# Drives of the state-space units written two at a time by GpSimd, and VectorE's first numerator two units later

**Profile.** How to read it: one execution, slowest core, us unless ns; L and a number is a source line. 1 busy time by engine, 2 the same in 40 slices (tenths; PEclk the granted TensorE clock), 3 DMA queues, 4 the chain that set the end, 5 groups by cost and what they waited for, 6 DMA issues and landing times.

```text
span 4261.3 us, 30394 instructions
## 1 busy us (share of the span) xinstructions
PE 3613.3 (85%) x8338; PEld 1490.2 (35%) x8338; DVE 3385.4 (79%) x2275; ACT 2967.3 (70%) x2105; POOL 2728.4 (64%) x1319
## 2 busy tenths in 40 slices
PE   5888888889688888888968888888896888888888
PEld 2333333335233333234523333323452333333344
DVE  6999997278699998727879999872787999987287
ACT  6999974065699997406479999740747999973074
POOL 4999987041499997604149999760415999975041
PEclk8999999989799999998979999999897999998889
DMA  2222321000122231100012223200001222320000
GB/s 66 85 99 94 119 69 31 0 8 1 60 94 89 99 119 68 28 0 8 1 60 97 93 92 124 75 16 0 8 4 66 94 94 94 114 89 1 0 8 8
DMA packets 67283, 242.54 MB, mean 57 GB/s; under 512 B 9125, under 2 KB 9945, under 8 KB 65849
## 3 DMA queue, kind: packets, MB, share of 16 engines
q1 hardware_dynamic: 67096, 240.41, 17.0%
HBM read 230.42 MB, written 9.96 MB: 56 GB/s over the span
## 4 chain that ended last, share of the span: by engine, by line
PE 43%; DVE 37%; issue 13%; ACT 4%; DVEq 1%; PEldq 0%; ACTq 0%; POOL 0%; POOLq 0%; SPq 0%; DMA 0%; PEld 0%
PE PS L1192 42%; DVE ARENA L937 24%; DVE ARENA L915 3%; DVE PS L862 2%; DVE ARENA L1149 1%; ACT ARENA L732 1%; DVE ARENA L830 1%; DVE ARENA L922 1%; PE PS L1413 1%; ACT ARENA L644 0%; PEldq L324 0%; ACT ARENA L633 0%; DVE ARENA L1135 0%; ACTq L324 0%; DVEq L933 0%
## 5 line engine op out<-in xcount | busy, mean ns | idle before, releaser
L1192 PE MATMUL PS<-ARENA,IDENT 128*128 128x512 f32 x3872 | 1873.9, 624 | 371.6 <-DVE ARENA L937 201.2
L464 POOL TENSOR_TENSOR ARENA<-ARENA 128x1024 f32<-128x1024 f32 x768 | 1789.5, 2368 | 122.0 <-DVE ARENA L922 89.3
L937 DVE TENSOR_TENSOR_SCAN ARENA<-PS,ARENA 128x1024 f32<-128x1024 f32 x768 | 1706.1, 2270 | 102.4 <-ACT PS L623 93.0
L1192 PE MATMUL PS<-ARENA 96*96 96x512 f32 (+7 forms) x3168 | 1289.3, 566 | 102.3 <-DVE ARENA L830 41.9
L1192 PEld LDWEIGHTS PS<-ARENA,IDENT 128*128 128x128 f32 x3872 | 706.3, 194 | 1536.7 <-DVE ARENA L937 629.4
L1192 PEld LDWEIGHTS PS<-ARENA 128*128 128x128 f32 (+4 forms) x3168 | 562.2, 183 | 812.3 <-issue 671.0
L644 ACT ACTIVATE ARENA<-ARENA,GCOL,A 128x2048 f32<-128x2048 f32 x384 | 783.4, 2087 | 2.4
L426 POOL TENSOR_TENSOR ARENA<-ARENA 128x1024 f32<-128x1024 f32 (+1 forms) x168 | 408.6, 2432 | 389.6 <-ACT ARENA L556 375.9
L633 ACT ACTIVATE ARENA<-ARENA 128x1024 f32<-128x1024 f32 x192 | 385.4, 2007 | 0.0
L780 ACT ACTIVATE ARENA<-ARENA,A 128x4608 f32<-128x4608 f32 x48 | 197.8, 4137 | 141.2 <-PE PS L1192 141.0
L505 ACT ACTIVATE GV<-GV,EPS 96x2 f32<-96x2 f32 x17 | 5.0, 295 | 354.9 <-DVE GV L823 354.9
(11 more groups left out here) (153 smaller groups left out, 2649.6 us busy)
## 6 DMA issues: line engine op xcount, KB each, us to landing
ARENA<-bc_rows SPq DMA_DIRECT2D x288, 512.0 KB, 3.7
STREAM<-bc_rows SPq DMA_DIRECT2D x96, 512.0 KB, 3.5
z_rows<-ARENA SPq DMA_DIRECT2D x12, 512.0 KB, 2.6
ARENA<-z_rows SPq DMA_DIRECT2D x12, 512.0 KB, 7.5
ARENA<-in_w SPq DMA_DIRECT2D x8, 576.0 KB, 5.5
ARENA<-in_ke SPq DMA_DIRECT2D x4, 1008.0 KB, 9.8
ARENA<-in_x SPq DMA_DIRECT2D x5, 768.0 KB, 5.2
STREAM<-in_x SPq DMA_DIRECT2D x4, 768.0 KB, 12.8
```

Source lines behind the costliest of these rows:

```text
L464: nc.gpsimd.tensor_tensor(slot, slot, by, ALU.mult).then_inc(drive_ready, 1)
L937: v.tensor_tensor_scan(w, a, w, 0.0, ALU.mult, ALU.add).then_inc(h_ready, 1)
L1192: return nc.tensor.matmul(to, w, x, start=start, stop=stop)
```

**Old kernel.**

| What | Value |
|---|---|
| time, median of 3 runs | 4266.89 us (4261.12 to 4267.83) |
| profiled execution: time, span | 4263.15 us, 4261.3 us |
| granted TensorE clock, mean | 0.934 of full speed |
| TensorE busy | 3613.3 us, 85% |
| VectorE busy | 3385.4 us, 79% |
| ScalarE busy | 2967.3 us, 70% |
| GpSimd busy | 2728.4 us, 64% |
| drives, GpSimd, 768 of 2368 ns | 1789.5 us |
| scans, VectorE, 768 of 2270 ns | 1706.1 us |
| weights, ScalarE, 384 of 2087 ns | 783.4 us |

**Reference program.**

```python
dt = softplus(dt @ W_dt + b_dt)
log_dA = einsum('bld,dn->bldn', dt, -exp(A_log))
dB_u = einsum('bld,bln->bldn', dt, B_mat) * u[..., None]
decay = exp(cumsum(log_dA, axis=1))
h = decay * cumsum(dB_u / (decay + 1e-12), axis=1)
y = einsum('bldn,bln->bld', h, C_mat) + u * D_param
```

**Patch.** Where the numerator of the next unit is GpSimd's, the drives k = 0, 1 are one instruction over two slots of the ring, and so are k = 2, 3; the numerator is broadcast over the two, and the semaphore goes up by 2 when the pair is done. GpSimd's own numerator then follows the first pair. Where the next numerator is VectorE's, the four drives stay single. VectorE's numerators are those of units 13, 15, ... 47 instead of 11, 13, ... 47.

```diff
-ON_VECTOR = range(11, UNITS, 2)
+ON_VECTOR = range(13, UNITS, 2)
...
                 for u in range(UNITS):
                     num = NUM[:, u % 2, :]
-                    for k in range(4):
-                        slot = RING[:, (4 * u + k) % SLOTS, :]
+                    single = u + 1 in ON_VECTOR
+                    for k in range(4) if single else (0, 2):
+                        at, n = (4 * u + k) % SLOTS, 1 if single else 2
+                        slots = RING[:, at:at + n, :]
                         if k % 2 == 0:
                             pool.wait_ge(weight_ready, b * (UNITS * 2) + (2 * u + k // 2 + 1))
                         if k == 0:
...
                         if k == 2:
                             pool.wait_ge(num_turned, b * UNITS + (u + 1))
                         by = num if k < 2 else NUMT[:, u % 2, :]
-                        nc.gpsimd.tensor_tensor(slot, slot, by, ALU.mult).then_inc(drive_ready, 1)
-                        if k == 1 and u + 1 < UNITS and u + 1 not in ON_VECTOR:
+                        nc.gpsimd.tensor_tensor(slots, slots, by.unsqueeze(1).to_broadcast([128, n, T]),
+                                                ALU.mult).then_inc(drive_ready, n)
+                        if k == 0 and u + 1 < UNITS and not single:
                             numerator(u + 1)
```

**After the run.** About level: a run takes 0.28% less time than it did.

The changed kernel takes 4252.66 us (median of 7 runs, 4251.39 to 4253.87), the kernel before beside it 4265.55 us (7 runs, 4261.12 to 4267.83). The ratio is 0.9972, with a 95% interval of 0.9962 to 0.9982, or 0.28% faster.

A forecast was written before the change was run, and what follows sets the result against it. The prediction took a cycle between ScalarE's decays and VectorE's scans to set the state-space pace, with GpSimd off it. One numerator less on VectorE per image gave 4266.9 - 3.1 = 4263.8 us, pairs adding nothing; range 4256 to 4272 us.

The forecast's parts named there:

- GpSimd off the cycle: State-space stage: a ScalarE-VectorE cycle of decays and scans sets the pace without GpSimd, so pairs bring nothing by themselves.
- a microsecond saved is a microsecond of the kernel: Whole kernel: the state-space saving was taken in full off the kernel time, 4266.9 - 3.1 = 4263.8 us.
- One numerator less on VectorE: Unit 11 of each image: its numerator leaves VectorE, worth about 0.78 us an image, 3.1 us in all.
- each drive is there for its scan: Odd units: unit 11's third drive is ready about when its scans want it, later units' 2 to 3 us early.
- The later landing of the pairs: GpSimd's paired drives: the first drive of two lands 2.3 us later; no new wait of the scans was counted.
- the start of an instruction: GpSimd's drives: pairs give back one instruction start for each two drives, put at 0.1 us.
- The rival: GpSimd's paired, broadcast drive 0.2 us slower than two singles: about 4279 us; chance 0.09 for slower by over 0.2%.

**Why the prediction was wrong.**

**The main cause.** 4263.8 us were forecast, from 4266.9, by the later start alone; measured were 4252.7 us against 4265.6. The pairs made the kernel faster, which the prediction had worth nothing. With the pairs of drives alone it took 4252.5 us against 4263.9 us of the kernel before beside it, the whole of the gain; with the later start of VectorE's numerators alone it took 4266.6 us. The pairs gain because VectorE's numerator is held while a GpSimd drive is under way, so a shorter stretch of drives lets VectorE go on sooner.

**The step that failed: GpSimd off the cycle.** The prediction saw that GpSimd waited 1.2 to 1.5 us for VectorE's numerators and took it to have slack, so that a faster GpSimd brings nothing. But that wait was of GpSimd's own making. VectorE's numerator, which reads two tensors from SBUF, is held while a drive is under way on GpSimd, and ends 1.08 us behind it: where the six drives ended at 454.70 us it ended at 455.78 us, though it had begun at 454.40. Two single drives made one are 0.15 us faster. The six drives ahead of the numerator take 13.80 instead of 13.95 us in the mean, and the cycle through them and ScalarE, of two pairs of units, takes 44.50 instead of 44.61 us in the median. The pairs also bring GpSimd to VectorE's first numerator in time: in three of four images that one took about 1.75 us before and 1.20 us with the pairs alone. With the pairs alone the 48 state-space units of an image are 5.8 us shorter over the four images. The test was one more product of 0.3 us on GpSimd, 72 times: inside the stretch of six drives the kernel took 4265.5 us and the cycle 44.73 us, ahead of the wait for the turned numerator 4253.1 us and 44.48 us. GpSimd has slack in one place and none in the other. The sign was in the rows of before: VectorE's numerator took 1.50 us in one place and 1.21 us in another. The prediction quoted both rows and read only their starts.

**The step that was mis-sized: a microsecond saved is a microsecond of the kernel.** The units with both parts are 8.8 us shorter, the kernel is 12.9 us faster. From the first scan of one image to that of the next it takes near 1058.0 or near 1061.4 us, and what comes behind the units makes up the difference. The kernel before had both lengths in its profile, the changed one only the short. With 1.1 us of serial work added to each image of the changed kernel it took 4254.1 us, with 2.2 us added 4266.6 us: the first 1.1 us cost 0.4 us an image, the second 3.1 us. So much of the gain comes in steps of about 3.4 us an image, and the changed kernel stays at the short length with 1.1 us an image added. Why there are two lengths is not shown. The granted clock in one stretch of 40 us was 0.79 of full speed before and 0.87 after, but it was 0.83 both with the pairs alone, at the short length, and with the 2.2 us added, at the long one; no run set the clock by itself. Which length an image gets was not predictable from the profile of before.

**One numerator less on VectorE, 3.1 us.** The later start brought nothing in either setting. With single drives GpSimd's lead ran out: its six drives ended at 232.50 us, and the numerator that began at 230.82 us was held until it had taken 2.77 us. The prediction had checked that each drive is there for its scan, not that GpSimd is idle for the numerator. With the pairs the later start shortens the units by 3.0 us in all. That this is close to the forecast is partly chance, as it is 1.1 to 1.7 us in three images and 0.8 us the other way in the first. The time stays (4252.5 and 4252.7 us), as the images are at the short length with and without it.

**What was right.** The later landing of the pairs cost next to nothing: VectorE's scans waited 102.4 us over the launch before, 102.2 us with the pairs alone and 104.1 us with both parts. The 0.1 us that the prediction put, without a row for it, at the start of an instruction was near what was measured (0.15). The rival, a paired drive slower than two single ones, did not come: 4.53 us against 4.67.

**What to carry to other kernels.**

Where one VectorE instruction of a form takes different times in different places, look at what GpSimd does beside it. Here a VectorE operation with two SBUF inputs was held inside its own busy time, and GpSimd, which then waited 1.2 us for that operation, had no slack. Ask of slack at which place it lies, and test it with one small instruction put there. In a kernel that repeats a long loop, take the lengths of the rounds from the trace before adding up microseconds: here 1.1 us more in a round cost 0.4 us, and the next 1.1 us cost 3.1 us.

**What was not expected of the hardware.**

An image's turn, from its first scan to that of the next image, has two lengths, 1057.7 to 1058.4 us and 1061.0 to 1061.8 us, in 30 turns of ten kernels whose units differ by up to 13.4 us a launch. VectorE's numerator ends 1.08 to 1.09 us behind GpSimd's drive whenever it begins over 0.15 us ahead of that end, and takes 1.20 to 1.23 us otherwise, over 148 numerators of two kernels. Added work was free where its engine waited for something else: two products in VectorE's wait of 3.66 us changed the time by 0.6 us, within the spread of single runs.
